# A product-key expert layer: gathered rows turned so that hits lie on the partitions, and another order of tiles

**Profiler page.** How to read it: one execution, slowest core, us unless ns; L and a number is a source line. 1 busy time by engine, 2 the same in 40 slices (tenths; PEclk the granted TensorE clock), 3 DMA queues, 4 the chain that set the end, 5 groups by cost and what they waited for, 6 DMA issues and landing times.

```text
span 1186.7 us, 20906 instructions
## 1 busy us (share of the span) xinstructions
PE 959.8 (81%) x6361; PEld 730.6 (62%) x6361; DVE 918.9 (77%) x4795; ACT 554.0 (47%) x1427; POOL 799.8 (67%) x789
## 2 busy tenths in 40 slices
PE   6744676898976798988698977698988688987999
PEld 5423263677763677674567674467784467774777
DVE  1568889797789789679889689969688979599550
ACT  1003255566245657243756344647334565527570
POOL 1057777777777777777778776778775778775700
PEclk9956768898989799988898999789998799999999
DMA  2023343587754478745377754368764367773765
GB/s 85 2 65 98 104 149 104 154 266 247 235 151 122 136 243 262 232 147 153 98 249 250 226 184 132 98 221 270 225 191 121 105 222 257 240 238 98 246 209 154
DMA packets 98690, 207.46 MB, mean 175 GB/s; under 512 B 19473, under 2 KB 24338, under 8 KB 98578
## 3 DMA queue, kind: packets, MB, share of 16 engines
q0 software_dynamic: 36864, 100.71, 28.5%
q1 hardware_dynamic: 61138, 105.15, 26.6%
q10 hardware_dynamic: 576, 0.26, 0.1%
HBM read 204.87 MB, written 1.18 MB: 174 GB/s over the span
## 4 chain that ended last, share of the span: by engine, by line
PE 59%; DVE 25%; ACT 6%; issue 6%; POOL 3%; DMA 1%; ACTq 0%; DVEq 0%
PE X L954 16%; PE X L965 14%; PE ACC L920 10%; DVE stage L692 6%; PE A L941 5%; DVE stage L691 5%; PE A L1053 5%; DVE rows L607 3%; POOL rows L406 3%; DVE top_i L636 3%; ACT rows L446 2%; PE B L1029 2%; DVE top L633 1%; PE A L1054 1%; ACT gd L455 1%
## 5 line engine op out<-in xcount | busy, mean ns | idle before, releaser
L406 POOL DMA_INDIRECT rows<-in_table,idx x768 | 796.0, 1036 | 324.5 <-issue 233.3
L446 ACT ACTIVATE rows<-rows,vals 128x128 f32<-128x128 f32 x768 | 229.6, 393 | 10.5 <-DVE vals L615 10.5
L941 PE MATMUL A<-stage 64*128 64x128 f32 x1536 | 137.4, 336 | 108.7 <-issue 66.4
L954 PE MATMUL X<-q2Td,stage 128*128 128x128 f32 x1536 | 203.6, 294 | 19.6 <-ACT stage L465 19.3
L954 PEld LDWEIGHTS X<-q2Td,stage 128*128 128x128 f32 x1536 | 197.4, 207 | 30.3 <-issue 28.1
L920 PE MATMUL ACC<-rows,ident 128*128 128x512 f32 x384 | 198.6, 658 | 10.4 <-ACT rows L446 10.4
L941 PEld LDWEIGHTS A<-stage 64*128 64x128 f32 x1536 | 120.4, 235 | 127.8 <-issue 80.4
L965 PEld LDWEIGHTS X<-stage,gd 128*128 128x128 f32 x1536 | 174.8, 192 | 5.3 <-issue 5.3
L965 PE MATMUL X<-stage,gd 128*128 128x128 f32 x1536 | 176.8, 275 | 0.0
L465 ACT ACTIVATE stage<-X 128x512 f32<-128x512 f32 x192 | 114.0, 596 | 124.9 <-PE X L954 117.1
L703 DVE TENSOR_TENSOR gd<-gd,stage 128x512 f32<-128x512 f32 x192 | 125.6, 690 | 58.3 <-ACT stage L465 57.8
(11 more groups left out here) (151 smaller groups left out, 868.7 us busy)
## 6 DMA issues: line engine op xcount, KB each, us to landing
stage<-in_down_t SPq DMA_DIRECT2D x192, 256.0 KB, 4.2
stage<-in_up_t SPq DMA_DIRECT2D x192, 256.0 KB, 3.7
rows<-in_table,idx POOLq DMA_INDIRECT x768
h<-in_txt SPq DMA_DIRECT2D x16, 64.0 KB
gd<-in_patches SPq DMA_DIRECT2D x1, 768.0 KB
out<-res SPq DMA_DIRECT2D x10, 64.0 KB
gd<-in_wq_ffn SPq DMA_DIRECT2D x1, 512.0 KB, 6.0
gd<-in_keys SPq DMA_DIRECT2D x1, 512.0 KB, 6.5
```

What stands on the lines that cost most here:

```text
L406: nc.gpsimd.indirect_dma_start(rows[:, k, :], None, table, bass.IndirectOffsetOnAxis(ap=idx[:, j, k:k + 1], axis=0)).then_inc(s_rows[c], 16)
L446: ins = nc.scalar.activation(up, up, ACT.Copy, scale=vals[:, k:k + 1])
L941: last = mm(A[:, 2 * (s % 2) + h, n * P:(n + 1) * P], hot_i[r, buf, n, :], hot_w[r, buf, n, :], start=True, stop=True)
L954: last = mm(X[:, s % 2, n * P:(n + 1) * P], w[:, n, :], q2Td[:], start=True, stop=True)
```

**Timings so far.**

| what | before |
|---|---|
| median of 3 runs | 1186.26 us (1179.7 to 1186.57) |
| the profiled execution: time, span | 1188.47 us, 1186.7 us |
| TensorE matmul, busy | 959.8 us (81%) |
| TensorE weight load, busy (beside the matmuls) | 730.6 us (62%) |
| VectorE, busy | 918.9 us (77%) |
| ScalarE, busy | 554.0 us (47%) |
| GpSimd, busy | 799.8 us (67%) |
| mean granted TensorE clock | 0.892 of full speed |
| moved by DMA, and mean rate | 207.46 MB, 175 GB/s |
| share of 16 DMA engines: gathers, other transfers | 28.5%, 26.6% |
| chain that ended last, by engine | PE 59%, DVE 25%, ACT 6%, issue 6%, POOL 3%, DMA 1% |

**Reference program.**

```python
q_tok = layernorm(h)                                # 2304 tokens x 128
s, idx = top_k(einsum('nhcf,hcef->nhce', qh, keys), 8)   # two key halves of 128, 8 heads
best_s, best_pos = top_k(all pairs of the two halves, 8)
indices = ...                                       # 8 heads x 8 = 64 hits of 16384 per token
w_down, w_up = w_down_embed[indices], w_up_embed[indices]
x = gelu(einsum('nd,nhkd->nhk', q_tok, w_down))
vals = x * softmax(best_s)
h = h + einsum('nhk,nhkd->nd', vals, w_up)
```

**Change tried.** One gather now fetches the 64 hits of two tokens, hits on the partitions: token h (0 or 1) of the pair has partitions 64h to 64h+63. For that the numbers of the hits and the softmax weights are transposed by TensorE and copied by ScalarE, and the queries go to DRAM and come back with each query repeated over 64 partitions (two transfers of 64 partitions x 4 KB for every eighth of a tile, three buffers). The factors are written into a zeroed buffer so that a window of 32 columns has them in the column of their token. The sum over the hits is then a matmul: 64 for a tile, each with 128 x 32 weights and 128 moving columns, into one of four groups of 32 output partitions, and nothing is scaled on ScalarE. `rows` has seven eighths of a tile where it had a whole one, the expert stream seven buffers where it had eight. Patch tile 1 becomes dense, so that the dense tiles are 1, 4, 7, 10, 13 and 16, and the last step is a gathered one.

```diff
+EIGHTHS = 8
+ROW_BUF = 7
+QREP_BUF = 3
-WBUF = 8
+WBUF = 7
...
-        rows = sb("rows", [P, NK, 2 * D])
+        qdram = nc.dram_tensor("qdram", (GATHERED, 4, 2, QUARTERS, 4 * D), F32).ap()
+        qrep = sb("qrep", [P, QREP_BUF, 2, 4, D])
+        rows = sb("rows", [P, ROW_BUF * K, 2 * D])
+        spread_v = sb("spread_v", [P, 2 * CH * 32 + 32])
...
+        def row(t, c):
+            return (t * EIGHTHS + c // K) % ROW_BUF * K + c % K
+        def by_chunk(lots_t, h):
+            return lots_t[h * NK:(h + 1) * NK, :].rearrange("p (ct h q a) -> p h q ct a", ct=4, h=2, q=QUARTERS)[:, h]
...
         def quarters(i, j):
+            t = 2 * i
             if j == 0:
-                return [(tile(i - 1, 0), 0, 2), (tile(i - 1, 0), 0, 3), (tile(i - 1, 1), 1, 0)]
-            return [(tile(i - 1, 1), 1, q) for q in (1, 2, 3)]
+                return [quarter(t - 1, 3) if i > 0 else None, quarter(t, 0), quarter(t, 1)]
+            return [quarter(t, 2), quarter(t, 3), quarter(t + 1, 0)]
...
             def gather(t):
-                for c in range(PH):
-                    if c % 2 == 0 and t > 0:
-                        pool.wait_ge(s_summed, (t - 1) * QUARTERS + (c // 2 + 1))
+                for c in range(EIGHTHS):
+                    before = t * EIGHTHS + c - ROW_BUF
+                    if before >= 0:
+                        pool.wait_ge(s_summed, before // 2 + 1)
                     for k in range(c * K, (c + 1) * K):
                         nc.gpsimd.indirect_dma_start(
-                            rows[:, k, :], None, table,
+                            rows[:, row(t, k), :], None, table,
...
+            def load_q(g):
+                if g < GATHERED_TILES * EIGHTHS:
+                    t, c = divmod(g, EIGHTHS)
+                    act.wait_ge(s_qdram, 16 * (t + 1))
+                    for h in range(2):
+                        r = slice(h * NK, (h + 1) * NK)
+                        act.dma_start(
+                            qrep[r, g % QREP_BUF, :, :, :].rearrange("p ct a d -> p ct (a d)"),
+                            qdram[t % GATHERED:t % GATHERED + 1, 2 * (c % 2):2 * (c % 2) + 2, h, c // 2, :]
+                            .to_broadcast([NK, 2, 4 * D])).then_inc(s_qrep[g % QREP_BUF], 16)
             def gelu(t, q):
...
+                first = t * EIGHTHS + 2 * q + QREP_BUF
+                for n in (first, first + 1):
+                    load_q(n)
-            def scale_up(t, q, first=0, last=CH):
-                act.wait_ge(s_vals, t * QUARTERS + (q + 1))
-                for k in range(q * CH + first, q * CH + last):
-                    up = rows[:, k, D:2 * D]
-                    ins = nc.scalar.activation(up, up, ACT.Copy, scale=vals[:, k:k + 1])
-                    if k % 4 == 3:
-                        ins.then_inc(s_scaled, 1)
+            def copy_numbers(t):
+                act.wait_ge(s_lot_n_p, t + 1)
+                for h in range(2):
+                    r = slice(h * NK, (h + 1) * NK)
+                    ins = nc.scalar.copy(idx[r, t % GATHERED, :].rearrange("p (q ct a) -> p q ct a", q=QUARTERS, ct=4),
+                                         by_chunk(B[:, 0:P], h))
+                ins.then_inc(s_idx, 1)
...
             def dots(t, j, q):
-                for k in range(q * CH, (q + 1) * CH):
-                    if k % K == 0:
-                        dve.wait_ge(s_rows[k // K], t * (16 * K) + 16 * K)
-                    last = nc.vector.tensor_tensor_reduce(rows[:, k, 0:D], rows[:, k, 0:D], qin[:, t % QIN_BUF, :], 1.0, 0.0,
-                                                          ALU.mult, ALU.add, x[:, k:k + 1])
+                for c in (2 * q, 2 * q + 1):
+                    eighth = t * EIGHTHS + c
+                    dve.wait_ge(s_rows[c], t * (16 * K) + 16 * K)
+                    dve.wait_ge(s_qrep[eighth % QREP_BUF], 32 * (eighth // QREP_BUF + 1))
+                    for k in range(c * K, (c + 1) * K):
+                        down = rows[:, row(t, k), 0:D]
+                        last = nc.vector.tensor_tensor_reduce(
+                            down, down, qrep[:, eighth % QREP_BUF, k % K // 4, k % 4, :], 1.0, 0.0,
+                            ALU.mult, ALU.add, x[:, k:k + 1])
...
             def factors(t, j, q):
-                nc.vector.tensor_tensor(vals[:, part], g[:, part], wts[:, j, part], ALU.mult).then_inc(s_vals, 1)
+                n = t * QUARTERS + q
+                for h in range(2):
+                    r = slice(h * NK, (h + 1) * NK)
+                    at = 16 + n % 2 * CH * 32 + 16 * h
+                    last = nc.vector.tensor_tensor(spread_v[r, at:at + (CH - 1) * 32 + 1:32], g[r, part], wts[r, j, part],
+                                                   ALU.mult)
+                last.then_inc(s_vals, 1)
             def result(t):
-                nc.vector.tensor_reduce(res[:, j, :], ACC[:].rearrange("p a d -> p d a"), AX_X,
-                                        ALU.add).then_inc(s_res, 1)
+                nc.vector.tensor_copy(res[:, j, :], ACC[:, 0, :]).then_inc(s_res, 1)
...
             def sum_up(t, j, q):
-                for n in range(q * group, (q + 1) * group):
-                    pe.wait_ge(s_scaled, t * (NK // 4) + (n + 1))
-                    last = mm(ACC[:], ident[:], rows[:, 4 * n:4 * n + 4, D:2 * D], start=n == 0,
-                              stop=n == NK // 4 - 1)
-                    if n == 0:
-                        mm(ACC[:, 0, :], ident[:], h1[:, j, :], start=False, stop=False)
+                n = t * QUARTERS + q
+                if q == 0:
+                    mm(ACC[:, 0, :], ident[:], h1[:, j, :], start=True, stop=False)
+                pe.wait_ge(s_vals, n + 1)
+                for a in range(4):
+                    for ct in range(4):
+                        at = 16 + n % 2 * CH * 32 + (4 * ct + a) * 32 - (4 * q + a)
+                        last = mm(ACC[32 * ct:32 * ct + 32, 0, :], spread_v[:, at:at + 32],
+                                  rows[:, row(t, CH * q + 4 * ct + a), D:2 * D], start=False,
+                                  stop=q == QUARTERS - 1 and a == 3)
                 last.then_inc(s_summed, 1)
```

More of the change, by code:

```diff
@@ L209, in program @@
         s_rows = [sem(f"s_rows{c}") for c in range(PH)]
-        s_x, s_g, s_vals, s_scaled, s_summed = sem("s_x"), sem("s_g"), sem("s_vals"), sem("s_scaled"), sem("s_summed")
+        s_x, s_g, s_vals, s_summed = sem("s_x"), sem("s_g"), sem("s_vals"), sem("s_summed")
+        s_lot_n, s_lot_n_p, s_lot_w, s_lot_w_p = sem("s_lot_n"), sem("s_lot_n_p"), sem("s_lot_w"), sem("s_lot_w_p")
+        s_wts, s_qdram = sem("s_wts"), sem("s_qdram")
+        s_qrep = [sem(f"s_qrep{n}") for n in range(QREP_BUF)]
         s_out = [sem(f"s_out{j}") for j in range(GATHERED)]
@@ L239, in tile, with quarter, stored_dense @@
         def tile(i, j):
[L240 removed]
+            return 1 + i * GATHERED + j
         def gathers(i):
[L243 removed]
+            return GATHERED if i < GROUPS - 1 else TILES - 2 - i * GROUP
+        def quarter(t, q):
+            return t, t % GATHERED, q
         def quarters(i, j):
+            t = 2 * i
             if j == 0:
[L248 to L249 removed]
+                return [quarter(t - 1, 3) if i > 0 else None, quarter(t, 0), quarter(t, 1)]
+            return [quarter(t, 2), quarter(t, 3), quarter(t + 1, 0)]
         def quarters_dense(i):
[L253 to L255 removed]
+            return [quarter(2 * i - 1, 1), quarter(2 * i - 1, 2), None] if i > 0 else [None] * 3
+        LAST = ([quarter(GATHERED_TILES - 2, q) for q in (2, 3)]
+                + [quarter(GATHERED_TILES - 1, q) for q in range(QUARTERS)])
         def stored(t):
             n = t // GATHERED
[L259 removed]
+            return 16 * (n + (P // PATCHES - 1 if n and t % GATHERED == 0 else 0))
+        def row(t, c):
+            return (t * EIGHTHS + c // K) % ROW_BUF * K + c % K
+        def by_chunk(lots_t, h):
+            return lots_t[h * NK:(h + 1) * NK, :].rearrange("p (ct h q a) -> p h q ct a", ct=4, h=2, q=QUARTERS)[:, h]
+        def stored_dense(i):
+            return 16 * (i + P // PATCHES - 1) if i else 0
         @block.sync
@@ L340, in _ @@
             sp.dma_start(keysT, keys).then_inc(s_ffn_w, 16)
-            for f in range(2):
-                load_next(f)
+            load_next(0)
             for i in range(GROUPS):
@@ L492, in project, with step @@
                 nc.scalar.copy(va[:, :, 0:DH], B[:, 0:P].rearrange("p (h j) -> p h j", j=DH)).then_inc(s_v, 1)
-            def step(f, three, patch=None, dense=None, work=nothing, ahead=None):
+            def step(f, three, t=None, before=None, patch=None, dense=None, work=nothing, ahead=None):
                 if three[0]:
@@ L515, in step @@
                 nc.scalar.copy((q2T if dense is None else q2Td)[:], B[:, 2 * P:3 * P]).then_inc(s_q2T, 1)
+                if dense is None:
+                    act.wait_ge(s_q2, f + 1)
```

(127 more changed lines are left out.)

92 lines of the change are left out of this document (54 added, 38 removed).

**Predicted.** The prediction took TensorE, and behind it VectorE, to bound the kernel where the change acts. 1186 - 77 (sums) - 15 (scaling) - 15 (tile order) + 20 (waits) = 1099 us, range 1040 to 1160.

**Outcome.** Change in run time: +3.0%.

The changed kernel takes 1219.7 us (median of 4 runs, 1214.25 to 1222.41) against 1183.05 us for the kernel before beside it: 1.030 times the time before, with a 95% interval of 1.027 to 1.034. It is slower by about 37 us, where a gain of 87 us had been forecast.

A forecast was written before the change was run, and what follows sets the result against it.

The forecast's parts named there:

- the deduction of 20 us for all waits: Whole kernel: 20 us taken off the gain for hops before gathers, 50 MB of query copies and VectorE as next limit.
- The price of the freed TensorE time: Sums of gathered rows: narrow passes side by side save 129 us of TensorE, about 77 us of it on the chain.
- The scaling on ScalarE: Scaling that feeds the sums: it disappears, saving perhaps 15 of its 24 us on the chain.
- the new order of tiles: End of the kernel: dense work moves out of the last stretch, net saving about 15 us.
- The tail: After the last step's transposes: 125 us becomes near 85 us, a 66 us last gather beside about 75 us dense work.
- The strongest way to the other side: Narrow passes run serially, query copies slow stream and gathers, 48 waits about 1 us: near 1205 us; 0.08 for slower.

**Why the prediction was wrong.**

The measured outcome, 1219.7 us or 1.030 times the time before, where 1099 us had been forecast, has one main cause: the copies of the queries, which bring each query back from DRAM repeated over 64 partitions. With all of them but the first few left out and all else kept the changed kernel takes 1143.5 us, with them 1219.7: they cost 76 us and turn a gain of 3% into a loss of 3%. With the same transfers issued but only a few bytes in each it takes 1155.5 us, so some 64 of the 76 us are for what the transfers move, 50 MB on the 16 DMA engines, and about 12 for their issue and the waits for them. Whether the bytes or the number of packets count was not tried apart.

- **The step that failed** is the deduction of 20 us for all waits, with "50 MB in all, on a DMA at about 55%" and VectorE named as the next limit. The 55% is a mean over the whole span. In the steps that form the products and the sums of a dense tile, where the expert stream runs, the DMA engines were busy 0.71 and 0.73 before; with the copies it is 0.87 and 0.93. The stream's slices, which had come in time, now hold up the products for 34 us in all, and in the tail the chain runs through a slice that takes 15.6 us to land. In place of 20 us the copies alone cost 76; at 20 us the kernel would have come to about 1164 us (an estimate: 1219.7 - 76 + 20).
- **The price of the freed TensorE time** was forecast as 77 us for 129 us of passes, a share of 0.60 taken from the chain. The sums did fall by 139 us (198.6 to 59.4). To price that, dead passes (matmuls whose results nobody reads) were put where the wide sums had been. Without the copies, 142 us of them cost 54 us, a share of 0.38: the mechanism holds, the term was too large. The step with most one-hot weights takes as long with the dead passes as without (63.3 and 64.5 us; VectorE is busy 59 us of either), and without them the granted clock is lower, 0.835 against 0.887, and TensorE's other passes are longer, so that only 95 of the 142 us show in its busy time. With the copies in place the same kind of dead work, 148 us, costs only 17 us. The chain of the kernel before could not show this: it says what ended last there, and the freed time ran at once into the next limit, the DMA engines.
- **The scaling on ScalarE** was to give 15 us of its 24 us on the chain, and **the new order of tiles** 15 us. With the copies left out and the dead work put in, the kernel takes 1197.4 us against 1184.5 before, 13 us more: all the rest of the change, these two, the new hops of hit numbers and weights through TensorE and ScalarE and the smaller buffers, gives nothing on balance. They were not tried apart, so which of them took back the 30 us stays open. The spans of that run (1196.0 against 1186.7 us) show where: the second dense step's attention mask comes 30.8 us earlier (255.0 against 285.8), the four periods of three steps after it take 733.9 against 728.9 us, and from the last dense step's mask to the end it takes 207.1 against 172.0 us. What came 31 us sooner at the front was paid with 35 us at the end.
- **The tail** was put at 85 us after the last step's transposes, with 66 us for the last 64 gathers (64 x 1.036). The gathers were put too short by the 0.30 us that GpSimd takes between two of them, 233.3 us of "issue" in their row of the page before. Without the copies the last 64 run from 1049.7 to 1133.8 us, 84 us, and the kernel ends 8.7 us later, 93 us in all. With the copies they take 84 us as well (1108.2 to 1192.2), but the kernel ends 28.4 us later, 112 us in all, and the chain runs through the stream's late slices. The gathers start only when the last search is over and its numbers have been transposed.
- **The strongest way to the other side** was put at 1205 us, not far from 1219.7, but in part by luck. It wanted the narrow passes one after the other, and they ran beside each other (39 ns a pass over the run; 46 had been taken from the four row groups of the attention scores). It wanted the gathers slowed, and they took 1026 ns each where it had been 1036. And it priced 48 waits of 1 us for the copies, where VectorE waited for them 8 times, 21 us in all, and TensorE's products for the stream 34 us. Only the slowed expert stream was as it said.

The ledger of the medians: 1184.5 before; +13 for order, scaling, hops and buffers, with TensorE's load put back; -54 for the narrow sums; +76 for the copies: 1219.7. The last two depend on their order: with the dead passes in, the copies cost 39 us (1236.8 against 1197.4), and beside the copies the narrow sums save 17. In the order of the ledger, the forecast missed by 56 us at the copies (76 for 20), by 23 at the sums (54 for 77) and by 43 at the rest (13 lost where 30 were to be gained).

**What to carry to other kernels.**

Before adding transfers, read the DMA share of the stretches in which a stream has to be in time, not the mean of the span: 0.71 and 0.73 in two steps of three left no room for copies that took 17.2% of the engines' time over the span, though the mean was 55%. A layout that saves an engine work and needs an operand replicated has to be charged for the bytes of the replication; here 2 queries of 512 bytes became 64 KB for every gather of 128 KB. And a gain taken from the chain is worth what it says only up to the next limit; giving the freed work back as dead work, with and without the suspected cause, shows that limit in two runs: 148 us of it cost 17 us beside the copies, 142 us cost 54 us without them.

**What the runs showed of the hardware.**

Narrow passes into four column groups, weight loads among them, took 39 ns each over the run (59.4 us for 1536), stretches at a lower granted clock included. In the tail of the changed kernel, where the clock was 1.00 (the 2.4 GHz level), they can be compared with passes that have the same 128 moving columns over the full array: 64 narrow ones took 1.93 us, 30 ns each, and 128 full ones 14.49 us, 113 ns each, 3.7 times the rate (start, length, what):

```profile
1201.81 14.49 PE X L1064 x128
1216.30 1.93 PE ACC L1012 x64
```

The Trainium skill ("TensorEngine Tiling (Array Packing)", Theoretical Speedup) gives up to four times for a small dimension of at most 32; the trace comes near that.

The granted clock and the time did not go together: over the whole run it was 0.835 at 1143.5 us and 0.866 at 1236.8 us. In the dense step of the period shown it was 1.00 before (the 2.4 GHz level throughout), 0.89 in the changed kernel and 1.00 again without the copies; in the step with the weights of the same period it was 0.69 to 0.79 in the three, and that step took 63 to 65 us each time, with VectorE busy 59 of them.
